# A graph kernel with three attention passes: another order of TensorE's work per chunk, and the last chunks of a pass in the loop's order

**Profile.** The page is one execution under the profiler, slowest core; times in us unless marked ns, Lnnn a source line. Parts: engine busy times, 40 slices in busy tenths (PEclk is TensorE's granted clock), DMA queues, the critical chain, the costliest instruction groups (busy, mean ns, idle before and its releaser), DMA issues. The chain is left out here.

```text
span 14363.4 us, 171130 instructions
## 1 busy us (share of the span) xinstructions
PE 12377.8 (86%) x42302; PEld 8090.6 (56%) x42302; DVE 11172.0 (78%) x14344; ACT 6967.5 (49%) x12615; POOL 10368.5 (72%) x10978
## 2 busy tenths in 40 slices
PE   4999999998399999999839999999983999999995
PEld 2566665565266666666526666656652666666663
DVE  5888888887488888888838888888884777777777
ACT  4555555554255555555425555555552444444442
POOL 6777777775777777777577777777767777777777
PEclk8888888888588888888858888888886999999997
DMA  2222222222121111112112211111112333333332
GB/s 85 73 76 73 77 76 73 76 76 67 28 43 43 44 43 43 43 43 44 37 27 43 45 43 43 43 43 44 43 39 61 104 103 103 103 103 103 103 105 68
DMA packets 696758, 908.35 MB, mean 63 GB/s; under 512 B 230550, under 2 KB 471100, under 8 KB 696044
## 3 DMA queue, kind: packets, MB, share of 16 engines
q1 hardware_dynamic: 231996, 457.29, 10.1%
q0 software_dynamic: 351504, 224.57, 9.9%
q10 hardware_dynamic: 113184, 225.69, 4.5%
HBM read 555.56 MB, written 351.12 MB: 63 GB/s over the span
## 5 line engine op out<-in xcount | busy, mean ns | idle before, releaser
L656 POOL DMA_INDIRECT g<-table,idx x7611 | 7182.3, 944 | 2698.3 <-issue 2286.8
L757 PE MATMUL bank<-tab,oh 128*128 128x448 f32 x24696 | 6213.7, 409 | 0.0
L757 PEld LDWEIGHTS bank<-tab,oh 128*128 128x128 f32 x24696 | 5118.4, 214 | 859.2 <-issue 426.6
L656 POOL DMA_INDIRECT g<-tablex,idx x2537 | 2394.4, 944 | 773.3 <-issue 773.3
L975 ACT ACTIVATE nodebuf<-nodebuf,key_at 128x384 bf16<-128x384 f32 x5488 | 2862.0, 601 | 31.6 <-DMA nodebuf<-digit 6.5
L774 PE MATMUL bank<-ad,ad_sel 4*128 4x512 f32 (+1 forms) x2352 | 1511.8, 770 | 638.3 <-DVE adf L1465 638.3
L1445 DVE TENSOR_REDUCE g<-bank 128x32 f32<-128x448 f32 x1764 | 1027.8, 608 | 1216.8 <-PE bank L757 1216.8
L757 PE MATMUL bank<-tab,oh_x 128*128 128x448 f32 x8232 | 1833.5, 373 | 0.0
L983 ACT ACTIVATE oh<-nodebuf 128x896 fp32r<-128x896 bf16 x1764 | 1612.8, 945 | 80.4 <-PE bank L757 17.0
L757 PEld LDWEIGHTS bank<-tab,oh_x 128*128 128x128 f32 x8232 | 1501.9, 188 | 226.7 <-issue 117.7
L1007 ACT ACTIVATE xw<-xw 128x512 f32<-128x512 f32 (+1 forms) x588 | 341.3, 580 | 2388.0 <-DVE xw L1485 2388.0
(11 more groups left out here) (262 smaller groups left out, 12881.7 us busy)
## 6 DMA issues: line engine op xcount, KB each, us to landing
state<-o_sb ACTq DMA_DIRECT2D x582, 288.0 KB
nodebuf<-keys SPq DMA_DIRECT2D x784, 192.0 KB
g<-table,idx POOLq DMA_INDIRECT x7611
auxx<-wide SPq DMA_DIRECT2D x97, 1056.0 KB
xd_in<-auxx SPq DMA_DIRECT2D x194, 512.0 KB
xe_t<-in_edge_attr SPq DMA_DIRECT2D x196, 256.0 KB
vmax<-o_sb ACTq DMA_DIRECT2D x194, 256.0 KB
g<-tablex,idx POOLq DMA_INDIRECT x2537
```

Source lines behind the costliest of these rows:

```text
L656: eng.indirect_dma_start(o, None, t[:, :], bass.IndirectOffsetOnAxis(ap=idx[k][:, j:j + 1], axis=0)).then_inc(e_g[k][j // (W // 2)], 16)
L757: last = eng.matmul(o, hot[:, b, at], tab[:, a, b, :], start=False, stop=(b == NN - 1 and a == 1))
```

**Timings so far.**

- median of three runs: 14362.79 us (14355.97 to 14373.3)
- the profiled execution: its own time, and its span: 14365.32 us, 14363.4 us
- PE busy: 12377.8 us, 86% of the span
- DVE busy: 11172.0 us, 78%
- POOL busy: 10368.5 us, 72%
- ACT busy: 6967.5 us, 49%
- granted TensorE clock, mean: 0.848

**Reference program.**

```python
def _gat(x, edge_index, W, att_s, att_d, bias, heads, ch, neg_slope):
    h = (x @ W.T).reshape(n, heads, ch)
    a_s = (h * att_s[None]).sum(-1)
    a_d = (h * att_d[None]).sum(-1)
    logits = leaky_relu(a_s[src] + a_d[dst], neg_slope)
    m = segment_max(logits, dst)
    ex = exp(logits - m[dst])
    denom = segment_sum(ex, dst)
    alpha = ex / (denom[dst] + 1e-16)
    return segment_sum(alpha[:, :, None] * h[src], dst).reshape(n, heads * ch) + bias
```

**Patch.** In the attention passes, TensorE's order for chunk v was `front(v)`, `source(v-1)`, pick 2 of chunk v, picks 0 and 1 of chunk v+1. It becomes `source(v-1)`, pick 2 of chunk v, `front(v)`, picks 0 and 1 of chunk v+1. The products themselves stay as they are. The last four chunks of a pass ran on ScalarE and VectorE in an order of their own; the first three of them now run through `chunk`, as in the loop, and the last one as before.

```diff
@@ -782,36 +782,36 @@
                     c = cols(i, k)
                     eng.matmul(p_as[:, 0:c], w_as[layer][:, :], h_sb[b][:, 0:c], start=True, stop=True).then_inc(E["pas"], 1)
 
-                def picks(i, k):
-                    pick(layer, i * NB + k, k % 2, 2)
-                    if type(i) is not int or i * NB + k + 1 < NC:
-                        for c in range(2):
-                            pick(layer, i * NB + k + 1, (k + 1) % 2, c)
+                def first_picks(i, k):
+                    for c in range(2):
+                        pick(layer, i * NB + k, k % 2, c)
 
                 eng.wait_ge(E["lo"], (layer + 1) * NN)
-                pick(layer, 0, 0, 0)
-                pick(layer, 0, 0, 1)
-                picks(0, 0)
+                first_picks(0, 0)
+                pick(layer, 0, 0, 2)
+                first_picks(0, 1)
                 front(0, 0)
-                front(0, 1)
-                source(0, 0)
-                picks(0, 1)
-                for k in range(2, NB):
+                for k in range(1, NB):
+                    source(0, k - 1)
+                    pick(layer, k, k % 2, 2)
                     front(0, k)
-                    source(0, k - 1)
-                    picks(0, k)
+                    first_picks(0 if k + 1 < NB else 1, (k + 1) % NB)
                 with eng.Fori(1, NI - 1) as i:
                     for k in range(NB):
+                        source(i - (k == 0), (k - 1) % NB)
+                        pick(layer, i * NB + k, k % 2, 2)
                         front(i, k)
-                        source(i - (k == 0), (k - 1) % NB)
-                        picks(i, k)
+                        first_picks(i if k + 1 < NB else i + 1, (k + 1) % NB)
+                source(NI - 2, NB - 1)
+                pick(layer, NC - NB, 0, 2)
                 front(NI - 1, 0)
-                source(NI - 2, NB - 1)
-                picks(NI - 1, 0)
+                first_picks(NI - 1, 1)
                 for k in range(1, NB):
                     source(NI - 1, k - 1)
+                    pick(layer, NC - NB + k, k % 2, 2)
                     front(NI - 1, k)
-                    picks(NI - 1, k)
+                    if k + 1 < NB:
+                        first_picks(NI - 1, k + 1)
                 source(NI - 1, NB - 1)
             node(3)
 
@@ -1041,10 +1041,13 @@
                         one_hot(layer, v + 3, 1)
 
                 def chunk(i, k):
+                    ahead = type(i) is not int or i * NB + k + 2 < NC
                     exps(i, k)
-                    one_hots(i, k)
+                    if ahead:
+                        one_hots(i, k)
                     refill(i if k + 1 < NB else i + 1, (k + 1) % NB)
-                    restart(i if k + 2 < NB else i + 1, (k + 2) % NB)
+                    if ahead:
+                        restart(i if k + 2 < NB else i + 1, (k + 2) % NB)
                     ends_in(i, k)
                     sloped(i if k + 1 < NB else i + 1, (k + 1) % NB)
                     ends_out(i, k)
@@ -1066,15 +1069,7 @@
                     for k in range(NB):
                         chunk(i, k)
                 for k in range(NB - 1):
-                    exps(NI - 1, k)
-                    if k + 2 < NB:
-                        one_hots(NI - 1, k)
-                    ends_in(NI - 1, k)
-                    ends_out(NI - 1, k)
-                    refill(NI - 1, k + 1)
-                    sloped(NI - 1, k + 1)
-                    if k + 2 < NB:
-                        restart(NI - 1, k + 2)
+                    chunk(NI - 1, k)
                 exps(NI - 1, NB - 1)
                 ends_in(NI - 1, NB - 1)
                 ends_out(NI - 1, NB - 1)
@@ -1504,11 +1499,14 @@
                 def chunk(i, k):
                     logits(i, k)
                     lead(i if k + 1 < NB else i + 1, (k + 1) % NB)
+                    ahead = type(i) is not int or i * NB + k + 2 < NC
                     j, m = (i if k + 2 < NB else i + 1), (k + 2) % NB
-                    picked(j, m, 0)
-                    picked(j, m, 1)
+                    if ahead:
+                        picked(j, m, 0)
+                        picked(j, m, 1)
                     sums(i, k)
-                    picked(j, m, 2)
+                    if ahead:
+                        picked(j, m, 2)
                 halves(layer)
                 for c in range(SEL):
                     picked(0, 0, c)
@@ -1524,14 +1522,7 @@
                     for k in range(NB):
                         chunk(i, k)
                 for k in range(NB - 1):
-                    logits(NI - 1, k)
-                    if k + 2 < NB:
-                        for c in range(2):
-                            picked(NI - 1, k + 2, c)
-                    sums(NI - 1, k)
-                    lead(NI - 1, k + 1)
-                    if k + 2 < NB:
-                        picked(NI - 1, k + 2, 2)
+                    chunk(NI - 1, k)
                 logits(NI - 1, NB - 1)
                 sums(NI - 1, NB - 1)
             eng.wait_ge(E["ts"], 3 * NC)
```

**Effect.** Change in run time: -3.6%.

| | before | after |
|---|---|---|
| median | 14365.23 us (4 runs, 14355.97 to 14373.3) | 13848.67 us (4 runs, 13848.2 to 13849.28) |
| ratio, 95% interval | | 0.9641 (0.9624 to 0.9657) |
| profiled execution, span | 14363.4 us | 13846.9 us |
| PE, DVE, POOL busy | 86%, 78%, 72% | 85%, 80%, 75% |
| granted TensorE clock, mean | 0.848 | 0.878 |

The change takes 516.6 us off.

The account below looks back on a forecast made before the run. It took the TensorE-VectorE loop as the bound before, GpSimd's 16.23 us a chunk after. At most 378 us from gathers, last chunks worth little, TensorE perhaps holding some: about 370 us off, 13,990 us, range 13,920 to 14,160.

Parts of the forecast that it names:

- what bounded the chunk before: Attention passes: a chunk is a loop between TensorE and VectorE, 17.57 us from transpose to transpose, with GpSimd not far behind.
- VectorE's wait of 2.52 us: VectorE's idle time until pick 2 lands; claimed to go, leaving its chunk at 15.05 us.
- the new limit and the saving between gathers: Attention passes: the chunk falls only to GpSimd's 16.23 us for 13 gathers, saving at most 378 us in three passes.
- TensorE holding some chunks above the floor: TensorE, with nearly no idle time before, may keep some chunks above GpSimd's floor; about 370 us off in all.
- these 378 us: Three attention passes save at most 7611 gathers x 0.0497 us = 378 us.
- the lead shrinks: GpSimd's lead over VectorE shrinks, named as why the last four chunks are worth little; no size of its own.
- the last four chunks: Putting the last four chunks in the loop's order is worth some tens of us at most by itself.
- The way to the other side: TensorE idles ahead of `source` and pick 2, its clock falls: 406 us more, 14,770 us; slower given 0.08.

**Why the prediction was right for the chunk and wrong for the pass.**

**The main cause of the measured outcome.** Before, a chunk of an attention pass was a loop through two engines. VectorE transposes the gathered rows and scans the destination terms; TensorE's `front` waits for that scan, and behind it in TensorE's queue stand `source` (the source terms) and pick 2 (the last of the three one-hot products that fetch columns of a later chunk), whose result VectorE needs before it goes on to the next logits and the next transpose. That took 16.9 us on average (2000 us / 118 transposes). The change takes `front` out of that row. VectorE's wait for TensorE's picks from 4000 to 6000 us (total us, times, longest us) was before

```profile
DVE g L1445 <- PE bank L757: 220.2, 114, 2.6
```

and is after

```profile
DVE g L1440 <- PE bank L757: 2.8, 8, 0.6
```

VectorE alone now needs 15.0 us a chunk, measured with two gathers a chunk left out, and GpSimd's 13 gathers of 1.25 us become the limit, 16.23 us. Over three passes that shortened the time from the first to the last gather by 358 us, and the three waits of GpSimd after its last gather by 158 us (of these the new order of the last four chunks brings 46 to 61 us, TensorE's order the rest), together the 516 us that were measured.

**Right: what bounded the chunk before.** The prediction called it the loop of TensorE and VectorE. Leaving out two gathers a chunk in the kernel before changed nothing (14367.92 us, a ratio of 0.9997), and running VectorE's scan ahead of its transpose, with TensorE's order untouched, brought 13933.08 us.

**Right: VectorE's wait of 2.52 us goes and its chunk falls to about 15.05 us.** The wait is gone in the trace after, and the chunk without the limit of GpSimd is 15.0 us.

**Right: the new limit and the saving between gathers.** The prediction put GpSimd's floor at 16.23 us a chunk and the saving at 378 us at most; 358 us were saved, and a gather takes 1.251 us with the idle time before it. The 20 us between the two are not TensorE holding some chunks above the floor, as the prediction allowed for: in the second and third pass the gathers start 1.249 us apart, at the floor, and the 20 us are in the first pass, where one wait for an index buffer, about five chunks in, takes 16.6 us. With two gathers a chunk fewer after the change, 681 us more went.

**Wrong: that these 378 us were all that three passes can save.** The step that failed is the reckoning of a pass by GpSimd's gathers alone, 7611 gathers by what each becomes shorter, which puts the time after the last gather at nothing. Before, GpSimd ran ahead of VectorE until it was three chunks in front, and from there on at VectorE's pace: over the second pass its gathers took 16.76 us a chunk and VectorE's transposes came 17.00 us apart. So the gathers showed only a part of what the loop cost, and the last gather was not the end of the pass: VectorE still had three chunks to transpose, and GpSimd stood idle for 81 us. That idle time is booked ahead of the next stage's gathers (line 617), in a row that the prediction did not read. Once GpSimd is the limit, its lead is one chunk, one chunk is left, and the wait is 29 us: 158 us in three passes that the sum did not have. The prediction did mention that the lead shrinks, but gave it no size. It is worth 112 us in three passes with TensorE's order alone, and 97 us on top of the new order of the last four chunks. The lead follows the limit: with two gathers a chunk left out after the change, GpSimd is three chunks ahead again and the three waits are back at 182 us, against 86 us.

**Right in size, but lost in the sum: the last four chunks.** They were called worth some tens of us at most. In the loop's order, with TensorE's order as before, they brought 61 us (14309.0 us). Before, these chunks were 20.7 to 25.0 us apart instead of 16.9, behind the pass's last gather, where their time counts in full. The sum then went on with 370 us in all, under its own term for the gathers, as if TensorE would eat this up again; it did not.

**The way to the other side did not come.** The fear was that TensorE's new idle times lower its clock and every chunk takes 17.57 us. TensorE does wait ahead of `source` (1.54 us in one chunk of the trace after) and is busy for less of the time, yet the granted clock from 4000 to 6000 us went from 0.84 to 0.88:

```profile
4000.00:6000.00 2000.00, 1871.66 (x6137) 1203.80 (x6136) 1687.35 (x2007) 1045.57 (x1888) 1470.86 (x1559) 0.84 0.20 43
```

is the stretch before (start and end, length, busy us and instructions of PE, PEld, DVE, ACT and POOL, granted clock, DMA share, GB/s), and after it is

```profile
4000.00:6000.00 2000.00, 1828.67 (x6406) 1265.63 (x6405) 1753.90 (x2095) 1101.15 (x1974) 1511.75 (x1603) 0.88 0.20 45
```

Some products still run at the lower of the two levels: in one chunk of the trace after, one pick's 14 products took 3.10 us and the next pick's 4.66 us. With 1.2 us to spare a chunk under GpSimd they cost nothing; the gathers of the second and third pass start 1.249 us apart all the same.

**What to carry to other kernels.**

When engines run a loop over chunks, write down the one row of operations that leads from a chunk to the next, and take out of it whatever the next chunk does not need yet; the gain ends at the next engine's own time, which a pass where that engine waits for nothing already shows. Then add the ends of the stages: an engine that ran ahead hides the difference as a wait after its last instruction, booked to the next stage, and the gain of the loop is counted by the engine that finishes last, not by the one that ran ahead. An engine that becomes the limit should hand work to those that now have time: half a gather a chunk moved from GpSimd to TensorE brought another 351 us.

The Trainium skill says in "GPSIMD Engine Reference", section "8. Key points", that indirect gathers have no engine but GpSimd. In the trace all 7611 + 2537 of them are on POOL, and no run here issued one from another engine. So the work was moved to TensorE as a one-hot product.

**What the runs showed of the hardware.**

The busy share hid the limit. After the change GpSimd issued gathers through the second and third pass without waiting for another engine, and yet it is less busy on the page than VectorE and TensorE, 75% against 80% and 85%, because 0.30 us between two gathers are booked as idle time that "issue" ends: 0.944 us busy in each 1.25 us. The Trainium skill, in "Perfetto Trace Analysis", section "Identifying the Most-Contended Engine", takes the occupancy of GpSimd as a fair measure of how close it is to its limit; the measurement differs here, since two gathers a chunk fewer took 681 us off at that share.

With more work on TensorE its granted clock stood higher. With half a pick more a chunk it was 0.96 from 4000 to 6000 us, against 0.88 after the change:

```profile
4000.00:6000.00 2000.00, 1953.35 (x7630) 1393.84 (x7629) 1858.14 (x2244) 1236.33 (x2118) 1511.80 (x1603) 0.96 0.22 50
```

TensorE issued 7630 products in that stretch instead of 6406, 19% more, and was busy for 1953 us instead of 1829, 7% more. The same two `source` products took 2.08 us in one chunk of the trace before and 1.13 us in one of the trace after, 1.8 times as long, where the levels of 1.2 and 2.4 GHz differ by 2. The Trainium skill, in "TensorE: Matmul & The Clock Gate", section "What's actually happening", says that the slower level is the default and activity releases it. By the number of products that TensorE issued, the three stretches agree in direction: 6137 before at 0.84, 6406 after at 0.88, 7630 here at 0.96. By its busy time they do not, 1872, 1829 and 1953 us, since a product at the lower level is booked as busy for longer, as the two `source` products show.
